# A decoder's second self-attention on one core: the order of the steps inside a pipeline segment is changed

### What is the reference?

```python
def _L1_attn_ref(x, Wk, bk, Wq, bq, Wv, bv, Wp, bp):
    k = x @ Wk + bk
    q = x @ Wq + bq
    v = x @ Wv + bv
    angle = jnp.outer(jnp.arange(t, ...), jnp.arange(half, ...))[::-1]
    k = _rotate(k, cos(angle), sin(angle))
    q = _rotate(q, cos(angle), sin(angle))
    wei = jnp.einsum('bic,bjc->bij', k, q) * c ** (-0.5)
    wei = jnp.where(mask, wei, -jnp.inf)
    wei = jax.nn.softplus(wei)
    out = wei @ v
    return out @ Wp + bp
...
x = x + _L1_attn_ref(_layernorm(x, axis=-1), ...)
```

### Which lines change?

The change reorders the calls of `segment` on all four engines, and splits the softplus: Abs stays with quad c and Exp and Ln are done for quad p at the head of ACT's next segment, with `weights` and `mask` also moved from c to p. On PE, `outputs` and `scores` go behind the projections and values, with `scores` ahead of `outputs`. `rotate_keys` goes from POOL to DVE, where one function `rotate` now does keys and queries. On DVE `residual` goes to the end and `statistics` to the head.

```diff
 # PE
             def segment(p, c, h, l, m):
...
                 if l:
                     turn_input(l)
-                if p:
-                    outputs(p)
-                if c:
-                    scores(c)
                 if h:
                     project(h, 2)
                     project(h, 3)
                     values_in(h)
+                if c:
+                    scores(c)
+                if p:
+                    outputs(p)
 # ACT
-            def softplus(q):
+            def absolute(q):
                 act.wait_ge(sem["w_ps"], q.at + UNIT)
                 act.wait_ge(sem["w"], q.at)
                 act.activation(ab[:], psum[:, W_BANK, :], ACT.Abs).then_inc(sem["abs"], UNIT)
+
+            def softplus(q):
                 act.wait_ge(sem["abs"], q.at + UNIT)
...
             def segment(p, c, h, l, m):
+                if p:
+                    softplus(p)
                 if h:
                     turned(h, 1, k_turned, "z1_ps", "rot_k")
                 if l:
                     input_copy(l, c)
-                if c:
-                    softplus(c)
                 if h:
                     turned(h, 3, q_turned, "z3_ps", "rot_q")
+                if c:
+                    absolute(c)
                 if m:
                     normalise_low(m)
 # POOL
-            def rotate_keys(q):
-                pool.wait_ge(sem["z0"], q.at + UNIT)
-                pool.wait_ge(sem["sin_k"], q.at + UNIT)
-                pool.tensor_tensor(kT[q.s][:], kT[q.s][:], k_turned[:], ALU.add).then_inc(sem["rot_k"], UNIT)
...
                 if c:
                     add_bias(c)
-                if h:
-                    times_sine(h, 1, k_turned, core.sin_k, "sin_k")
-                    rotate_keys(h)
                 if m:
                     roots(m)
-                if h:
+                if p:
+                    mask(p)
+                if h:
+                    times_sine(h, 1, k_turned, core.sin_k, "sin_k")
                     times_sine(h, 3, q_turned, core.sin_q, "sin_q")
-                if c:
-                    mask(c)
 # DVE
-            def rotate_queries(q):
-                dve.wait_ge(sem["sin_q"], q.at + UNIT)
-                dve.wait_ge(sem["z2"], q.at + UNIT)
-                dve.tensor_tensor(qT[q.s][:], qT[q.s][:], q_turned[:], ALU.add).then_inc(sem["rot_q"], UNIT)
+            def rotate(q, j, dst, part, ready, done):
+                dve.wait_ge(sem[ready], q.at + UNIT)
+                dve.wait_ge(sem[f"z{j}"], q.at + UNIT)
+                dve.tensor_tensor(dst[q.s][:], dst[q.s][:], part[:], ALU.add).then_inc(sem[done], UNIT)
...
             def segment(p, c, h, l, m):
-                if c:
-                    rotate_queries(c)
-                if h:
-                    times_cosine(h, 0, kT, core.cos_k, p)
                 if m:
                     statistics(m, h)
-                if p:
-                    residual(p)
+                if c:
+                    rotate(c, 0, kT, k_turned, "sin_k", "rot_k")
+                if h:
+                    times_cosine(h, 0, kT, core.cos_k, p)
+                if c:
+                    rotate(c, 2, qT, q_turned, "sin_q", "rot_q")
                 if h:
                     times_cosine(h, 2, qT, core.cos_q, p)
-                if c:
-                    weights(c)
+                if p:
+                    weights(p)
                 if m:
                     normalise_high(m)
                 if h:
                     values_copy(h, p)
+                if p:
+                    residual(p)
```

More of the change, by code:

```diff
@@ L2122, in segment @@
                     add_bias(c)
+                if m:
+                    roots(m)
+                if p:
+                    mask(p)
                 if h:
                     times_sine(h, 1, k_turned, core.sin_k, "sin_k")
-                    rotate_keys(h)
-                if m:
-                    roots(m)
-                if h:
                     times_sine(h, 3, q_turned, core.sin_q, "sin_q")
-                if c:
-                    mask(c)
             wide_segments(pool, N_QUADS, segment)
@@ L2189, in segment @@
             def segment(p, c, h, l, m):
+                if m:
+                    statistics(m, h)
                 if c:
-                    rotate_queries(c)
+                    rotate(c, 0, kT, k_turned, "sin_k", "rot_k")
                 if h:
                     times_cosine(h, 0, kT, core.cos_k, p)
-                if m:
-                    statistics(m, h)
-                if p:
-                    residual(p)
+                if c:
+                    rotate(c, 2, qT, q_turned, "sin_q", "rot_q")
                 if h:
                     times_cosine(h, 2, qT, core.cos_q, p)
-                if c:
-                    weights(c)
+                if p:
+                    weights(p)
                 if m:
```

### What does the profiler show before the change?

The page is one execution under the profiler, slowest core; times in us unless marked ns, Lnnn a source line. Parts: engine busy times, 40 slices in busy tenths (PEclk is TensorE's granted clock), DMA queues, the critical chain, the costliest instruction groups (busy, mean ns, idle before and its releaser), DMA issues. The chain is left out here.

```text
span 2344.9 us, 51133 instructions
## 1 busy us (share of the span) xinstructions
PE 1839.0 (78%) x16174; PEld 1342.2 (57%) x16174; DVE 1731.1 (74%) x4035; ACT 1496.6 (64%) x2635; POOL 1236.2 (53%) x1186
## 2 busy tenths in 40 slices
PE   3777777699999944544477569999967999999998
PEld 2555555366666622222245447777755777777776
DVE  4899996588888849999566547888866656665653
ACT  1788888377777735555365648777744666666665
POOL 2556666488888837788576537888850000000000
PEclk9899999699999955555587869999997999999999
DMA  5000000110100030000000000000000000000000
GB/s 141 2 1 0 0 0 2 30 34 22 32 22 22 15 108 1 0 0 0 1 1 0 0 15 10 8 5 8 1 1 1 10 9 0 9 9 9 9 9 10
DMA packets 63116, 32.46 MB, mean 14 GB/s; under 512 B 27736, under 2 KB 59568, under 8 KB 63024
## 3 DMA queue, kind: packets, MB, share of 16 engines
q1 hardware_dynamic: 60576, 30.42, 4.9%
q10 hardware_dynamic: 2448, 0.90, 0.2%
HBM read 27.12 MB, written 4.19 MB: 13 GB/s over the span
## 5 line engine op out<-in xcount | busy, mean ns | idle before, releaser
L3189 DVE SCALAR_TENSOR_TENSOR m_z<-psum,bias_col,m_hb 128x304 f32<-128x304 f32 x256 | 135.1, 532 | 145.1 <-ACT m_hb L3034 133.9
L182 POOL TENSOR_SCALAR mln_ve<-mln_mv 128x4 f32<-128x4 f32 x16 | 3.8, 238 | 432.9 <-DVE mln_mv L160 432.9
L3034 ACT ACTIVATE m_hb<-psum,bias_col 128x304 f32<-128x304 f32 x256 | 131.3, 513 | 140.3 <-PE psum L2930 137.4
L2933 PE MATMUL psum<-m_xt,w_gate 128*128 128x304 f32 x512 | 174.3, 422 | 7.6 <-DVE m_z L3189 7.2
L1412 POOL TENSOR_TENSOR x_gated<-x_score,x_gate 128x1232 f32<-128x1232 f32 x64 | 168.6, 2635 | 13.4 <-ACT x_score L1347 10.4
L2930 PE MATMUL psum<-m_xt,w_fc 128*128 128x304 f32 x512 | 174.2, 422 | 0.6 <-ACT m_xt L3026 0.6
L2942 PE MATMUL psum<-m_hid,w_proj 128*128 128x304 f32 x512 | 170.2, 419 | 0.0
L1354 ACT COPY x_pT<-psum 77x512 f32<-77x512 f32 x256 | 136.3, 582 | 46.0 <-PE psum L1225 44.4
L470 POOL TENSOR_SCALAR_AFFINE_SELECT a_prob<-a_prob 128x1024 f32<-128x1024 f32 x128 | 137.8, 1099 | 51.6 <-ACT a_prob L515 51.0
L1419 POOL TENSOR_TENSOR x_gated<-x_gated,x_rden 128x1232 f32<-128x1232 f32 x64 | 143.9, 2249 | 36.0 <-DVE x_rden L1498 30.9
L509 ACT ACTIVATE a_prob<-psum 128x1024 f32<-128x1024 f32 x128 | 129.5, 1030 | 45.7 <-PE psum L619 29.0
(11 more groups left out here) (407 smaller groups left out, 5637.3 us busy)
## 6 DMA issues: line engine op xcount, KB each, us to landing
x_ctx<-in_ctx_dram SPq DMA_DIRECT2D x32, 154.0 KB
x_mask<-in_mask_BxSxS_ik_dram SPq DMA_DIRECT2D x64, 77.0 KB, 2.6
x_resident<-in_x_dram SPq DMA_DIRECT2D x8, 512.0 KB, 7.1
out_dram<-x_resident SPq DMA_DIRECT2D x8, 512.0 KB, 3.2
x_gate<-in_fside_BxSxS_dram SPq DMA_DIRECT2D x16, 154.0 KB, 2.5
w_fc<-in_L_ffn_w_c_fc_dram SPq DMA_DIRECT2D x1, 2048.0 KB, 9.2
w_gate<-in_L_ffn_w_gate_dram SPq DMA_DIRECT2D x1, 2048.0 KB, 14.4
const<-in_const_dram SPq DMA_DIRECT2D x1, 607.0 KB, 6.5
```

Of the source, the lines that this page charges most:

```text
L2933: pe.matmul(psum[:, 4 + k % 2, 0:N * K], core.w_gate[:, e, f * P:(f + 1) * P], rhs, start=True, stop=True).then_inc(sem["g_ps"], PER_STEP)
L3034: act.activation(hb[:, k % 2, :], psum[:, 2 + k % 2, 0:N * K], ACT.Identity, bias=bias[:, fcb + k:fcb + k + 1]).then_inc(sem["h"], PER_STEP)
L3189: dve.scalar_tensor_tensor(out=z[:, k % 2, :], in0=psum[:, 4 + k % 2, 0:N * K], scalar=bias[:, gb + k:gb + k + 1], in1=hb[:, k % 2, :], op ...
```

### What were the times without the change?

| | before |
|---|---|
| median of 3 runs | 2346.51 us (2341.09 to 2348.45) |
| the profiled execution's own time | 2346.61 us |
| its span in the profile | 2344.9 us |
| the pass in question, from its first `statistics` to its last `residual` | 1154.87 to 1350.64 us, 195.8 us |
| busy share of the whole span: PE, DVE, ACT, POOL | 78%, 74%, 64%, 53% |

### What happened to the run time?

Run time went down by 2.3%.

The changed kernel takes 2292.39 us (median of 4 runs, 2286.51 to 2297.11) against 2344.08 us for the kernel before in the same comparison (4 runs): a ratio of 0.9774, 95% interval 0.9752 to 0.9795. A second comparison, of five runs with nine, gave 2292.38 us and 0.9766 (0.9753 to 0.978). The profiled execution took 2297.11 us, 49.5 less than the profiled one of before (2346.61).

What follows compares the result with a forecast made beforehand. Bound: a circle of waits through ACT, DVE and PE, no engine full. Twelve beats of 8.2 (98.4) plus 21.7 make 120.1 us, 45.4 less than 165.5; with 1 us at the head, 2346.6 - 46.4 = 2300 us, range 2290 to 2323.

Steps and rivals of the forecast that it cites:

- the old circle: Loop before the change: one chain of waits through ACT, DVE and PE, softplus to transposes to scores, fills a 10.37 us beat.
- The term for the port: DVE in the loop: a rotation waits for half of POOL's power on the shared port, adding 0.4 us for a beat of 8.2.
- the last beats: Segments 13 to 15, statistics and normalisation running out: ACT's circle once at 7.7 and twice at 7.0, together 21.7 us.
- the head: Ahead of the first Abs: 1 us of gain, between 0 and 2, as `roots` waits less but first scores wait for more projections.
- GpSimd's relief: K rotation moved from POOL to DVE: the 1.27 us POOL saves is worth nothing by itself, since POOL idles 2.26 us a beat.
- the clock's 0.66: Loop before the change: the mean beat of 11.03 us is 0.66 above 10.37, as PE's clock falls after long rests.
- ACT's circle: New order: Abs, `normalise_low`, table load to Ln, `weights` on DVE, scores on PE, back to Abs, 7.66 us.
- DVE's circle: New order: `weights`, scores, outputs, `values_copy`, `residual`, statistics, rotations and cosines, back to `weights`, 7.79 us without port waits.
- my 98.4: Forecast time in us for the 12 full segments of the loop, at a beat of 8.2 us each.
- the port rival: Both DVE rotations wait out a whole POOL instruction: beat 10.1, 23 us back, 2323 us; chance 0.16.
- the clock rival: PE's clock still falls in as many beats as before, slowing scores and outputs: 18 us back, 2318 us; chance 0.14.
- The clock: PE in the loop: granted clock at 1.00, since its rest falls from 3.28 to 1.2 us a beat.

Runs made afterwards that it cites:

- the cosine edit: Changed kernel with both cosines moved on DVE behind `weights` and `normalise_high`, into DVE's rest before the outputs: 2291.48 us, ratio 0.9763.
- The two experiments in which PE rested 2.3 and 3 us: Changed kernel with outputs ahead of scores on PE: 2327.3 us; changed kernel with Exp and Ln put back behind Abs of the same quad on ACT: 2336.21 us.

### Why was the prediction right?

The forecast was 2300 us within 2290 to 2323, with a beat of 8.2 us; measured 2292.4, with a beat of 7.86. The mechanism held: the old circle was broken where the prediction said, and the two circles that it worked out for the new order are the two longest. The term for the port was mis-sized, and three smaller things came otherwise: the last beats, the head and GpSimd's relief.

- *The bound before.* The circle of 10.37 us and the clock's 0.66 on top were right: the kernel before with a busy TensorE ran at 10.37 to 10.47 in its first thirteen beats.
- *ACT's circle, 7.66.* Laid bare by the cosine edit: 7.51. The difference is mostly `normalise_low`, which follows Abs after 0.50 us (1221.81 to 1222.31), where I had taken 0.67.
- *DVE's circle, 7.79 undisturbed.* In the loop the beat is 7.82 and 7.89 in turn. That `weights` would be held by DVE's queue and not by Ln, and that the scores' wait would be ended by `weights`, is in the rows above.
- *The port, +0.4.* This term was wrong. I had the Q rotation meet half of the power on POOL. It does meet it, and neither waits (below). Over 12 full beats that is 4.1 us less than my 98.4 (1174.64 to 1268.92 is 94.3): 4.8 for the term, less 0.8 because the beat is 7.86 and not 7.79.
- *The last three beats.* Forecast 21.7 (7.7 and twice 7.0, by ACT's circle), measured 22.9 (7.55, 7.54 and 7.76). The rows, of DVE and of PE:

```profile
1271.07 1.51 DVE L2165 TENSOR_TENSOR a_kT<-a_kT,a_k_turned 128x512 f32<-128x512 f32 x1
1278.61 1.52 DVE L2165 TENSOR_TENSOR a_kT<-a_kT,a_k_turned 128x512 f32<-128x512 f32 x1
...
1288.79 0.69 DVE L2177 SCALAR_TENSOR_TENSOR a_wt<-psum,a_ab 128x512 f32<-128x512 f32 x1 [0.54 <-issue]
1289.63 2.05 PE L2013 MATMUL psum<-a_kT,a_qT 128*128 128x128 f32 x8 [4.82 <-DVE a_wt L2177]
```

With the statistics gone, the K rotation comes earlier, meets `add_bias` and takes 1.5 us, so that DVE's circle still decides the first two of these beats: the port rival's mechanism, where the order allows it. In the last beat `weights` waits for Ln, as forecast, but the scores run at 1.2 GHz after a rest of 4.82 us and take 0.9 more, of which the forecast had taken in 0.2: the clock rival's mechanism, once.
- *The head.* 1.6 us, forecast 1.
- *GpSimd's relief, "worth nothing by itself".* Wrong by 4 us: I read POOL's rest off the old beat. In the new one POOL would be full.
- *The clock.* 1.00 in the loop, as forecast; PE rests 1.0 to 1.1 us ahead of the scores (1.6 in the first beat). The two experiments in which PE rested 2.3 and 3 us lost it again in some of the beats; with the softplus in one piece that cost 19.8 us, near the 18 that the clock rival had for the changed kernel.

The sum of the errors is 46.4 + 4.1 - 1.1 + 0.6 = 50.0 us for the pass. That gives 2296.6, and the profiled execution took 2297.1. The remaining 4 us to the median lie within the spread of the kernel (2286 to 2297 over runs of the same program), and that part of the distance from 2300 is chance. The traces here show one place of the spread: the pass starts at 1149.7 to 1157.1 us in them, although all that stands ahead of it is the same code.

### What carries over to other kernels?

In a software pipeline where no engine is full, look for the circle: follow one beat from an instruction to its next occurrence through whatever wait ended last, and check that the pieces add up to the beat. A step leaves the circle when its result is used a segment later and no long step stands ahead of it in its queue, so split the long step at the point where other work can go between. Then list the next circles, because two of nearly equal length must be cut together. Read an engine's spare time off the new beat and not off the old one.

### What did the runs show of the hardware?

Whether a rotation on VectorE (an addition of two SBUF tiles) waits depends on what runs on GpSimd. A 128x512 addition there holds it back (1.47 to 1.52 us in place of 0.66, in the beats at either end of the loop), and a rotation holds back even a small GpSimd instruction, as the timelines of POOL and DVE in the changed kernel show:

```profile
1225.40 0.51 POOL L2095 TENSOR_SCALAR a_ve<-a_mv 128x4 f32<-128x4 f32 x1 [0.47 <-DVE a_mv L2144]
1225.98 0.23 POOL L2096 TENSOR_SCALAR a_lower<-a_mv 128x4 f32<-128x4 f32 x1
1226.17 1.04 POOL L2100 TENSOR_TENSOR a_rstd<-a_ve,minus_half 128x4 f32<-128x4 f32 x1
```

`a_ve` takes 0.51 us beside the K rotation and 0.23 without one. But the power at 1226.17 runs for 1.04 us, and the Q rotation, from 1226.39 to 1227.07 in its midst, takes its usual 0.68. The groups of the loop, shapes apart, say it for all 12 beats:

```profile
L2100 POOL TENSOR_TENSOR a_rstd<-a_ve,minus_half 128x4 f32<-128x4 f32 x12 | 12.5, 1041 | 0.0
...
L2165 DVE TENSOR_TENSOR a_qT<-a_qT,a_q_turned 128x512 f32<-128x512 f32 x12 | 8.2, 680 | 0.0
```

The Trainium skill ("SBUF — State Buffer", section "SBUF: two separate sides") has the port pair that VectorE and GpSimd share locked for the whole instruction. The trace agrees for the wide instructions and not for the power (1.04 us, 128x4). Why the power does not hold the rotation back, no run shows.

The second surprise is the filler: 2.6 us of useless matrix products in each beat made the 15 intervals 9.5 us shorter, because after rests of 0.7 us the granted clock stayed at 2.4 GHz, where after rests of 2.5 to 3.3 us it had fallen in eight of the first thirteen beats (those of 11.2 to 12.1 us).
